# Graph attention layer, second layer: edge weights in one-hots made tile by tile on VectorE, rows summed as gathered, and the next group's logits made in the softmax chain's pauses

## The chip, the core and the metric

The kernel runs on one core of one Trainium2 chip. The metric is the device time of one execution in microseconds (us); lower is better. Engines are named as in the profile: PE (TensorE, with PEld its weight loads), DVE (VectorE), ACT (ScalarE), POOL (GpSimd), SP (SyncE, which here only issues transfers).

## What is computed

Two graph layers over 6250 nodes of 128 features and 206250 edges, sorted by destination. The second is the one that the change touches:

```python
ld = node_feats @ we_dst
ls = node_feats @ we_src
logit = ld[dst] + ls[src] + be
logit = jnp.where(logit >= 0, logit, NEG_SLOPE * logit)
m = jax.ops.segment_max(logit, dst, num_segments=N)
ev = jnp.exp(logit - m[dst])
denom = jax.ops.segment_sum(ev, dst, num_segments=N)
a = ev / denom[dst]
hv = node_feats @ w_proj + b_proj
msg = hv[src] * a[:, None]
c = jax.ops.segment_sum(msg, dst, num_segments=N)
```

`c` then goes through elu, two dense layers, a batch norm and a layer norm.

## The kernel before

The edges are cut into 1612 tiles of 128 (T). The first layer (L-numbers up to about 980) is left alone by the change; it ends about 2640 us into the span. Then a short stage writes the table `x1_tab` (a node's features, a one, and its source logit), and the second layer runs: 62 groups of 26 tiles (SC = 26, HC = 13), two groups to a pass of a hardware loop, with `q` the number of the group and `s = q % 2` its half of each double buffer.

For each group five things happen.

- POOL gathers the 26 tiles' source rows out of `x1_tab` into `G`, 128 rows of 528 bytes for each tile (L456). It runs two groups ahead: the slots of a half group are free again once their tiles have been read.
- SP loads for the group (`load_group`) the lists `mts`, the broadcast list `near` (832 KB), and 26 windows of 128 destination logits out of `ld_d`, one 512-byte transfer for each tile (L380) into `LW`. The 26 addresses come out of `base` by two register loads of 13 numbers (L241). SP starts on group q+2 when the softmax of group q has its `dif` (`after(sp, dif_ok, q - 1)` for group q).
- ACT turns `near` into one-hots `OH2` (L595, L601), and PE transposes `LW` (`tr_windows`, L800), which ACT spreads into `LWd` (L606). PE multiplies the two for each tile (`dst_logit`, L809), which picks each edge's destination logit into one row of PSUM; the source logits are added by one more matmul (L816).
- The softmax chain goes from there to and fro between ACT, DVE and PE (`low` L611, `lg`, two scans, a row through PE at L821, a scan, a column through PE at L825, `dif` L1080, Exp L619, transposed by PE at L832, L833, copied to `evr` by ACT at L623).
- The sums: ACT scales the rows of a tile by their weights (`Gs`, L631), DVE makes 0/1 one-hots of the destinations 13 tiles at a time (`EQ`, L1085), PE multiplies them into one of four PSUM banks (`sums`, L844), and DVE adds the result to the window of `cacc` where the tile's destinations lie, scaling what stood there (`sum_up`, L1094). DVE loads the 13 window addresses of half a group into registers ahead of tiles 0 and 13 (L241).

Each engine works its instructions off in the order in which they are written; what is waited for is written out by hand with semaphores. On PE, `tr_windows` of group q+1 stands inside the softmax chain of group q, three of its `dst_logit` behind the chain, and the other 23 alternate with the sums of q.

Of the kernel before, what the change touches and what calls it, by code (L numbers as in the profile page):

```python
# [7 lines left out]
F = 128  # L8
# [29 lines left out]
def build(nc, x, src, dst, W1, b1, W2, b2, W3, b3, we_dst, we_src, be, w_proj, b_proj,  # L38
# [19 lines left out]
    with ctx:  # L58
# [3 lines left out]
        def sem(name):  # L62
            return ctx.enter_context(nc.semaphore(name))
# [75 lines left out]
        EQ = [z([HC, 128]) for _ in range(2)]  # L139
        LWd = z([2, SC * SC])  # L140
        Gs = [z([128]) for _ in range(4)]
# [11 lines left out]
        lrow = [EQ[p].rearrange("p a b -> p (a b)")[0:1, 0:CH] for p in range(2)]  # L153
        lprod = [EQ[p][:, SB:2 * SB, :] for p in range(2)]
# [29 lines left out]
        eq_ok, gs_ok, t_mm, sum_ok = sem("eq_ok"), sem("gs_ok"), sem("t_mm"), sem("sum_ok")  # L184
# [229 lines left out]
        def _(pool):  # L414
# [68 lines left out]
            for q in range(PASSES * 2):  # L483
                for j in range(SC):
                    if j % HC == 0:
                        after(pool, gs_ok, (q - 2) * SC + j + HC)
                        after(pool, z_mm, q - 1)
                    gather(G[:, q % 2 * SC + j, :], x1_tab[:, :], q * SC + j).then_inc(rows_landed[q % 2], 16)
# [3 lines left out]
        def _(act):  # L492
# [115 lines left out]
            def weights(q, s, more):  # L608
                act.wait_ge(z_mm, q + 1)
                after(act, lg_ok, q)  # L610
                nc.scalar.mul(low[0:SC, :], bank[4 + s][0:SC, 0:T], SLOPE).then_inc(low_ok, 1)  # L611

                if more:
                    near_square(q + 1, 1 - s, 0)
                    near_hot(q + 1, 1 - s, 0)
                    spread_windows(q + 1, 1 - s)
                act.wait_ge(dif_ok, q + 1)
                after(act, ev_tr, q)
                nc.scalar.activation(exd[0:SC, :], dif[0:SC, :], ACT.Exp).then_inc(exp_ok, 1)  # L619
                act.wait_ge(ev_tr, q + 1)  # L620
                after(act, sum_ok, (q - 1) * SC)
                after(act, gs_ok, (q - 1) * SC)
                nc.scalar.copy(evr[:, s], bank[7][:, 0:2 * SC].rearrange("p (a t) -> p a t", a=2)).then_inc(ev_ok, 1)  # L623

            def scale_rows(q, s, j):
                t = q * SC + j
                u = (s * SC + j) % 4
                if j == 0:
                    act.wait_ge(ev_ok, q + 1)
                after(act, t_mm, t - 3)  # L630
                nc.scalar.activation(Gs[u], G[:, s * SC + j, 1:F + 1], ACT.Copy, scale=evr[:, s, 0, j:j + 1]).then_inc(gs_ok, 1)  # L631

            def second(i, last=False):
                for s in range(2):
                    q = i * 2 + s
                    more = not (last and s == 1)
                    weights(q, s, more)
                    for j in range(SC):
                        scale_rows(q, s, j)
                        if more and j == SC // 5:  # L640
                            near_square(q + 1, 1 - s, 1)
                        if more and j == 2 * (SC // 5):
                            near_hot(q + 1, 1 - s, 1)

            act.wait_ge(cleared, 3)
            spread_windows(0, 0)
            for c in range(2):
                near_square(0, 0, c)
                near_hot(0, 0, c)
# [43 lines left out]
        def _(pe):  # L693
# [118 lines left out]
            def softmax_mm(i, s, more):  # L812
                q = i * 2 + s

                pe.wait_ge(rows_landed[s], (i + 1) * (16 * SC))
# [12 lines left out]

                pe.wait_ge(exp_ok, q + 1)
                after(pe, ev_ok, q)  # L830
                settle(pe, "pe")
                nc.tensor.transpose(bank[7][:, 0:SC], exd[0:SC, 0:T], ident[0:SC, 0:SC])  # L832
                nc.tensor.matmul(bank[7][:, SC:2 * SC], exd[0:SC, T:T + 1].broadcast_to([SC, 128]), ident[0:SC, 0:SC],  # L833
                                 start=True, stop=True).then_inc(ev_tr, 1)

            def sums(q, s, j):

                t = q * SC + j
                u = (s * SC + j) % 4
                pe.wait_ge(gs_ok, t + 1)  # L840
                if j % HC == 0:
                    pe.wait_ge(eq_ok, 2 * q + j // HC + 1)
                after(pe, sum_ok, t - 3)
                nc.tensor.matmul(bank[u][:, 0:128], Gs[u], EQ[j // HC][:, j % HC, :], start=True, stop=True).then_inc(t_mm, 1)  # L844

            def second(i, last=False):
                for s in range(2):
                    q = i * 2 + s
                    more = not (last and s == 1)
                    softmax_mm(i, s, more)  # L850
                    if more:
                        for j in range(3):
                            dst_logit(q + 1, 1 - s, j)
                    for j in range(SC):
                        sums(q, s, j)
                        if more and j >= 3:
                            dst_logit(q + 1, 1 - s, j)

            tr_windows(0, 0)
# [39 lines left out]
        def _(dve):  # L899
# [182 lines left out]
            def columns(q, c):  # L1082

                after(dve, t_mm, (q - 1) * SC + (c + 1) * HC)
                v.tensor_tensor(EQ[c], iota_n[:, :].unsqueeze(1).broadcast_to([128, HC, 128]),  # L1085
                                relT[:, ds(q * SC + c * HC, HC)].unsqueeze(2).broadcast_to([128, HC, 128]), ALU.is_equal).then_inc(eq_ok, 1)
# [100 lines left out]
```

## Time and profile before

| what | value |
|---|---|
| median of 3 runs | 5921.0 us (5919.12 to 5925.38) |
| the profiled execution's own time | 5915.74 us |
| its span | 5913.9 us |
| mean granted TensorE clock | 0.71 of full speed |
| PE busy | 4111.8 us, 70% |
| DVE busy | 2319.1 us, 39% |
| ACT busy | 2065.1 us, 35% |
| POOL busy | 3181.6 us, 54% |

The span runs from the first to the last instruction. Shares of busy time are averages over both layers, and say little about which wait ends last in the second.

### The profile page before, as it was taken

The numbers are of one execution on the slowest core, as the hardware profiler recorded it, in microseconds if no ns is written. First come the engines' busy times: TensorE is split into PE (matmuls) and PEld (weight loads), VectorE is DVE, ScalarE is ACT, GpSimd is POOL, SyncE is SP. The second block draws the span as 40 slices with busy tenths as digits, with TensorE's granted clock in tenths as the row PEclk, the third lists the DMA queues.
The fourth block names the chain that finished last, engine by engine and source line by source line (L and its number), as shares of the span: only waits on it lengthen the run. The fifth ranks groups of instructions, "written<-read, shape, count | busy, mean of one in ns | idle before, by whom it ended". The sixth has DMA issues, their size and how long they took to land.

```text
span 5913.9 us, 96396 instructions
## 1 busy us (share of the span) xinstructions
PE 4111.8 (70%) x19691; PEld 2793.3 (47%) x19691; DVE 2319.1 (39%) x6315; ACT 2065.1 (35%) x3882; POOL 3181.6 (54%) x3273
## 2 busy tenths in 40 slices
PE   3677777777777777773666666666666666666676
PEld 2566666666666666661333333333333333333333
DVE  2344444444444444463333333333333333333335
ACT  1333333333333333343333333333333333333333
POOL 4666666666666666625555555555555555555540
PEclk8899999999999999996555555555555555555556
DMA  5444444444444444422222222222222222222210
GB/s 126 126 131 131 129 125 131 131 121 132 131 125 128 131 126 127 132 68 69 57 54 54 54 54 54 54 54 54 54 54 54 54 54 54 54 54 54 54 41 23
DMA packets 409332, 503.92 MB, mean 85 GB/s; under 512 B 101159, under 2 KB 330081, under 8 KB 409118
## 3 DMA queue, kind: packets, MB, share of 16 engines
q0 software_dynamic: 104832, 216.49, 15.0%
q1 hardware_dynamic: 301598, 284.83, 14.9%
q14 instruction: 196, 1.61, 0.1%
q10 hardware_dynamic: 2690, 0.73, 0.1%
q8 instruction: 16, 0.26, 0.0%
HBM read 486.41 MB, written 15.26 MB: 85 GB/s over the span
## 4 chain that ended last, share of the span: by engine, by line
PE 31%; another core or an unknown queue 30%; issue 18%; ACT 8%; DVEq 5%; DVE 4%; SPq 2%; ACTq 1%; DMA 1%; POOL 0%; POOLq 0%
PE bank L844 12%; PE bank L809 7%; PE bank L744 4%; PE bank L743 3%; ACT Z L537 3%; DVEq L241 3%; ACT Z L543 2%; ACT Z L553 2%; DVE Z L1094 1%; PE bank L765 1%; PE bank L750 1%; ACTq L196 1%; SPq L380 1%; DVE Z L1085 1%
## 5 line engine op out<-in xcount | busy, mean ns | idle before, releaser
L456 POOL DMA_INDIRECT G<-x_tab,srcT x1612 | 1604.7, 995 | 1426.1 <-ACT Z L631 966.7
L456 POOL DMA_INDIRECT G<-q_tab,srcT x1612 | 1524.8, 946 | 968.4 <-remote 477.7
L844 PE MATMUL bank<-Z 128*128 128x128 f32 x3224 | 1196.8, 487 | 660.1 <-DVE Z L1094 493.7
L844 PEld LDWEIGHTS bank<-Z 128*128 128x128 f32 x3224 | 787.0, 311 | 1212.9 <-DVE Z L1094 605.0
L1094 DVE SCALAR_TENSOR_TENSOR Z<-Z,evr,bank 128x128 f32 x1612 | 560.7, 348 | 1940.5 <-remote 837.3
L743 PE MATMUL bank<-ident,G 128*128 128x128 f32 x3224 | 723.7, 310 | 667.8 <-ACT Z L543 413.3
L631 ACT ACTIVATE Z<-G,evr 128x128 f32<-128x128 f32 x1612 | 579.7, 395 | 1524.3 <-remote 775.0
L809 PE MATMUL bank<-Z 128*26 128x128 f32 x3224 | 966.0, 410 | 25.2 <-issue 21.4
L980 DVE TENSOR_TENSOR accT<-accT,bank 128x128 f32 x1612 | 452.2, 281 | 1156.5 <-PE bank L765 688.0
L743 PEld LDWEIGHTS bank<-ident,G 128*128 128x128 f32 x3224 | 542.5, 211 | 741.7 <-issue 711.2
L548 ACT ACTIVATE Z<-bank 128x512 f32<-128x512 f32 x403 | 240.6, 597 | 1528.7 <-remote 1181.9
L744 PE MATMUL bank<-Z 128*128 128x128 f32 x3224 | 694.4, 301 | 0.0
L963 DVE TENSOR_TENSOR_SCAN Z<-Z,bank 128x512 f32<-128x512 bf16 x403 | 515.8, 1280 | 158.8 <-issue 134.0
L744 PEld LDWEIGHTS bank<-Z 128*128 128x128 f32 x3224 | 555.8, 216 | 0.0
L809 PEld LDWEIGHTS bank<-Z 128*26 128x26 f32 x3224 | 288.2, 133 | 352.8 <-issue 331.7
L750 PE MATMUL bank<-Z,W3s 128*128 128x512 f32 x806 | 445.4, 636 | 0.6 <-issue 0.5
L765 PE MATMUL bank<-Z 128*128 128x128 f32 x3224 | 427.0, 275 | 5.2 <-DVE accT L980 5.2
L765 PEld LDWEIGHTS bank<-Z 128*128 128x128 f32 x3224 | 392.6, 192 | 7.4 <-issue 3.5
L970 DVE TENSOR_SCALAR Z<-iota,endT 128x128 f32<-128x128 f32 x1612 | 352.3, 297 | 0.0
L756 PEld LDWEIGHTS bank<-ident,Z 128*128 128x128 f32 x1612 | 206.8, 144 | 230.7 <-issue 229.9
L537 ACT ACTIVATE Z<-Z,cols 128x512 bf16<-128x512 bf16 x403 | 294.0, 730 | 40.2 <-issue 40.2
L543 ACT ACTIVATE Z<-Z,ones 128x512 f32<-128x512 bf16 x403 | 287.0, 712 | 0.0
(153 smaller groups left out, 2338.9 us busy)
## 6 DMA issues: line engine op xcount, KB each, us to landing
Z<-p_tab SPq DMA_DIRECT2D x1612, 64.0 KB
Z<-meta SPq DMA_DIRECT2D x62, 896.0 KB
Z<-meta SPq DMA_DIRECT2D x62, 832.0 KB
Z<-meta SPq DMA_DIRECT2D x62, 768.0 KB
G<-q_tab,srcT POOLq DMA_INDIRECT x1612
G<-x_tab,srcT POOLq DMA_INDIRECT x1612
Z<-ld_d SPq DMA_DIRECT2D x1612, 0.5 KB
x_tab<-X SPq DMA_DIRECT2D x13, 264.0 KB, 2.1
```

What stands on the lines that cost most here:

```text
L456: return pool.indirect_dma_start(to, None, of, bass.IndirectOffsetOnAxis(ap=srcT[:, t:t + 1], axis=0))
L537: nc.scalar.activation(SQ[ring(g)], bc[:, 0, g * CH:(g + 1) * CH], ACT.Square, bias=neg_p).then_inc(dist_ok, 1)
L631: nc.scalar.activation(Gs[u], G[:, s * SC + j, 1:F + 1], ACT.Copy, scale=evr[:, s, 0, j:j + 1]).then_inc(gs_ok, 1)
L743: nc.tensor.matmul(o, G[:, g * GT + j, 0:F], ident[:, :], start=True, stop=False)
L744: last = nc.tensor.matmul(o, Pwin[:, g * GT + j, :], OH[ring(g)][:, j * 128:(j + 1) * 128], start=False, stop=True)
L750: nc.tensor.matmul(bank[2 + g % 2][:, :], W3s[:, :], M1[ring(g)], start=True, stop=True).then_inc(v_mm, 1)
L765: last = nc.tensor.matmul(bank[6 + g % 2][:, j * 128:(j + 1) * 128], STs[ring(g)][:, j * 128:(j + 1) * 128], EOH[ring(g)][:, j, :], start= ...
L809: nc.tensor.matmul(bank[4 + s][0:SC, 0:T], LWd[:, s, j * SC:(j + 1) * SC], OH2[j // HC][:, j % HC * T:(j % HC + 1) * T], start=(j == 0), s ...
L844: nc.tensor.matmul(bank[u][:, 0:128], Gs[u], EQ[j // HC][:, j % HC, :], start=True, stop=True).then_inc(t_mm, 1)
L963: v.tensor_tensor_scan(out=S[ring(g)], data0=bc[:, 1, g * CH:(g + 1) * CH], data1=bank[2 + g % 2][:, :], initial=NEG if first else S[ring( ...
L980: v.tensor_tensor(win, win, bank[6 + g % 2][:, j * 128:(j + 1) * 128], ALU.add).then_inc(acc_ok, 1)
L1094: v.scalar_tensor_tensor(out=win, in0=win, scalar=evr[:, s, 1, j:j + 1], in1=bank[(s * SC + j) % 4][:, 0:128], op0=ALU.mult, op1=ALU.add). ...
```

## The change

In the second layer `EQ`, `Gs` and ACT's `scale_rows` are gone. DVE makes for each tile one array `EW[u]` in one instruction (`weigh`): it compares the numbers 0 to 127 with the edge's destination and multiplies by the edge's weight. PE takes the gathered rows `G` as they are and `EW[u]` in `sums`; POOL waits for those matmuls (`t_mm`) instead of for ACT. DVE makes the first three `EW` ahead of its address load, and then one ahead of each `sum_up`.

PE makes 6, 2, 7 and 4 of the next group's `dst_logit` behind the chain's four visits to PE; the seven left stand behind each third sum. The windows, `near` squares and one-hots are made a group earlier: ACT does those of group q+2 behind `evr` of group q, and PE transposes the windows of q+2 behind the first sum of group q. SP's `load_group` is not touched.

```diff
-                        after(pool, gs_ok, (q - 2) * SC + j + HC)
+                        after(pool, t_mm, (q - 2) * SC + j + HC)
...
-                if more:
-                    near_square(q + 1, 1 - s, 0)
-                    near_hot(q + 1, 1 - s, 0)
-                    spread_windows(q + 1, 1 - s)
                 act.wait_ge(dif_ok, q + 1)
...
+                if more:
+                    spread_windows(q + 2, s)
+                    for c in range(2):
+                        near_square(q + 2, s, c)
+                        near_hot(q + 2, s, c)
...
+                dst_logits(6)
...
+                dst_logits(2)
...
-                if more:
-                    tr_windows(q + 1, 1 - s)
+                dst_logits(7)
...
+                dst_logits(4)
...
-                pe.wait_ge(gs_ok, t + 1)
-                if j % HC == 0:
-                    pe.wait_ge(eq_ok, 2 * q + j // HC + 1)
+                pe.wait_ge(ew_ok, t + 1)
                 after(pe, sum_ok, t - 3)
-                nc.tensor.matmul(bank[u][:, 0:128], Gs[u], EQ[j // HC][:, j % HC, :], start=True, stop=True).then_inc(t_mm, 1)
+                nc.tensor.matmul(bank[u][:, 0:128], G[:, s * SC + j, 1:F + 1], EW[u], start=True, stop=True).then_inc(t_mm, 1)
...
                     for j in range(SC):
                         sums(q, s, j)
-                        if more and j >= 3:
-                            dst_logit(q + 1, 1 - s, j)
+                        if j == 0 and not last:
+                            pe.wait_ge(ev_ok, q + 1)
+                            tr_windows(q + 2, s)
+                        if more and j % 3 == 2:
+                            for k in rest:
+                                dst_logit(q + 1, 1 - s, k)
+                                break
...
+            def weigh(q, s, j):
+
+                t = q * SC + j
+                u = (s * SC + j) % 4
+                if j == 0:
+                    dve.wait_ge(ev_ok, q + 1)
+                after(dve, t_mm, t - 3)
+                v.tensor_scalar(EW[u], iota_w, relT[:, ds(t, 1)], evr[:, s, 0, j:j + 1], ALU.is_equal, ALU.mult).then_inc(ew_ok, 1)
...
-                    columns(q, 0)
+                    for j in range(3):
+                        weigh(q, s, j)
                     for j in range(SC):
                         if j % LD == 0:
                             here = bases(mybir.EngineType.DVE, q * SC + j, LD)
+                        if j + 3 < SC:
+                            weigh(q, s, j + 3)
                         sum_up(q, s, j, here)
-                        if j == 1:
-                            columns(q, 1)
```

PE in the loop before, from the source logits of a group (L816) on: the window transpose L800 of the next group waits for its transfers (`lw_in`) between the chain's second and third visit.

```order
L816 MATMUL bank<-ident,G 26x128 [waits rows_landed1]
L818 ISA
L196 ISA [waits sc_ok]
L821 MATMUL bank<-ident,Z 1x26 [waits run_ok]
L822 ISA
L196 ISA [waits run_ok]
L825 MATMUL bank<-ones,run 26x1 [waits cr]
L797 ISA
L196 ISA [waits lw_in0]
L800 MATMUL bank<-ident,Z 128x26 [waits lw_ok]
L829 ISA
L196 ISA [waits exp_ok]
```

PE in the loop after the change, from the last visit of the chain on (L826, L827 are L832, L833 of before; L795 is `dst_logit`, L838 `sums`, L786 the window transpose).

```order
L826 MATMUL bank<-ident,Z 128x26 [waits lw_ok]
L827 MATMUL bank<-ident,Z 128x26
L795 MATMUL bank<-Z 26x128 x4
L836 ISA
L196 ISA [waits ew_ok]
L838 MATMUL bank<-Z,G 128x128 [waits sum_ok]
L848 ISA
L783 ISA [waits ev_ok]
L196 ISA [waits lw_in0]
L786 MATMUL bank<-ident,Z 128x26 [waits lw_ok]
L836 ISA
L196 ISA [waits ew_ok]
```

The transpose, and its wait for the transfers, has moved from inside the chain to behind the first sum, and 25 sums stand behind it.

DVE after the change, two tiles of the sums (L1086 is `weigh`, L1094 `sum_up`); before, the three rows L1092, L196, L1094 ISA and the L1094 on `Z` are all that there is for a tile.

```order
L196 ISA
L1086 ISA [waits t_mm]
L1086 TENSOR_SCALAR Z<-iota,relT,evr 128x128
L1092 ISA
L196 ISA [waits t_mm]
L1094 ISA [waits sum_ok]
L1094 SCALAR_TENSOR_TENSOR Z<-Z,evr,bank 128x128
```

A tile has gone from four rows of DVE to seven.

## Rows read from the trace of the kernel before

**Rows 1.** The page: busy us of each engine (share of the span) xinstructions.

```profile
PE 4111.8 (70%) x19691; PEld 2793.3 (47%) x19691; DVE 2319.1 (39%) x6315; ACT 2065.1 (35%) x3882; POOL 3181.6 (54%) x3273
```

**Rows 2.** Windows, second layer: stretch, length, busy us (x), PEclk, DMA share, GB/s.

```profile
2700.00:5700.00 3000.00, 2033.64 (x6861) 1122.88 (x6861) 901.43 (x2268) 995.12 (x2041) 1587.23 (x1595) 0.52 0.21 55
```

**Rows 3.** The Exp L619: durations in ns, first and last start.

```profile
L619 ACT ACTIVATE Z<-Z x62: 306/310/312, 2789.2 to 5764.4; 26x129 f32<-26x129 f32 x62
```

**Rows 4.** Timeline of ACT, Exp of two groups: start us, length us.

```profile
4049.72 0.31 ACT L619 ACTIVATE Z<-Z 26x129 f32<-26x129 f32 x1 [0.44 <-issue]
...
5722.15 0.31 ACT L619 ACTIVATE Z<-Z 26x129 f32<-26x129 f32 x1 [0.23 <-DVE Z L1080]
```

**Rows 5.** Waits in the second layer: us in total, times, longest.

```profile
DVE Z L1094 <- remote: 837.3, 147, 7.5
```

**Rows 6.** Timeline of DVE, sums of one group.

```profile
4061.97 0.35 DVE L1094 SCALAR_TENSOR_TENSOR Z<-Z,evr,bank 128x128 f32 x1 [0.16 <-DVE Z L1094]
4062.48 0.35 DVE L1094 SCALAR_TENSOR_TENSOR Z<-Z,evr,bank 128x128 f32 x1 [0.16 <-DVE Z L1094]
...
4069.34 0.35 DVE L1094 SCALAR_TENSOR_TENSOR Z<-Z,evr,bank 128x128 f32 x1 [0.93 <-PE bank L844]
4070.62 0.35 DVE L1094 SCALAR_TENSOR_TENSOR Z<-Z,evr,bank 128x128 f32 x1 [0.93 <-PE bank L844]
4074.10 0.35 DVE L1094 SCALAR_TENSOR_TENSOR Z<-Z,evr,bank 128x128 f32 x1 [3.13 <-issue]
4078.34 0.35 DVE L1094 SCALAR_TENSOR_TENSOR Z<-Z,evr,bank 128x128 f32 x1 [3.89 <-PE bank L844]
4084.73 0.35 DVE L1094 SCALAR_TENSOR_TENSOR Z<-Z,evr,bank 128x128 f32 x1 [6.05 <-remote]
```

**Rows 7.** Timeline of POOL, first and last gather of a run of 13.

```profile
4065.93 0.94 POOL L456 DMA_INDIRECT G<-x_tab,srcT  x1 [8.63 <-ACT Z L631]
...
4080.91 0.94 POOL L456 DMA_INDIRECT G<-x_tab,srcT  x1 [0.30 <-issue]
```

**Rows 8.** Windows with and without gathers, columns as in rows 2.

```profile
4059.00:4065.00 6.00, 5.73 (x18) 3.17 (x18) 4.40 (x9) 5.34 (x10) 0.00 (x0) 0.50 0.01 1
...
4067.20:4072.10 4.90, 4.90 (x16) 2.46 (x16) 1.04 (x3) 1.61 (x4) 3.75 (x4) 0.50 0.24 56
...
4068.00:4084.00 16.00, 10.66 (x34) 5.34 (x32) 1.74 (x5) 1.83 (x5) 10.50 (x12) 0.50 0.23 52
```

**Rows 9.** Timeline of PE at the start of the second layer.

```profile
2745.23 0.27 PE L809 MATMUL bank<-Z 128*26 128x128 f32 x1 [1.92 <-issue]
2748.04 0.37 PE L809 MATMUL bank<-Z 128*26 128x128 f32 x1 [2.54 <-issue]
```

**Rows 10.** Timeline of SP, loads of one group.

```profile
4053.47 0.02 SPq L375 DMA_DIRECT2D Z<-meta  x1
...
4057.86 5.45 SPq L380 DMA_DIRECT2D Z<-ld_d  x13
...
4066.48 18.36 SPq L380 DMA_DIRECT2D Z<-ld_d  x13
```

**Rows 11.** Timeline of SP, start of the second layer.

```profile
2704.09 0.34 SPq L375 DMA_DIRECT2D Z<-meta  x1
...
2706.26 8.83 SPq L380 DMA_DIRECT2D Z<-ld_d  x15
```

**Rows 12.** Timeline of PE, end of the sums and softmax chain.

```profile
4043.60 0.80 PE L844 MATMUL bank<-Z 128*128 128x128 f32 x2
...
4047.05 0.24 PE L821 MATMUL bank<-ident,Z 26*1 26x26 f32 x2 [1.67 <-DVE Z L1061]
...
4050.90 1.48 PE L809 MATMUL bank<-Z 128*26 128x128 f32 x6
```

**Rows 13.** Issues: KB each, median us from issue to landing.

```profile
out<-Z SPq DMA_DIRECT2D x12, 256.0 KB, 2.0
```

**Rows 14.** Timeline of DVE in the first layer: four one-hots in a row.

```profile
1486.93 0.87 DVE L970 TENSOR_SCALAR Z<-iota,endT 128x128 f32<-128x128 f32 x4
```

More of the change, by code:

```diff
@@ L138, in build @@
         OH2 = [z([HC * T]) for _ in range(2)]
-        EQ = [z([HC, 128]) for _ in range(2)]
+        lrows = [z([SB * 2, 128]) for _ in range(2)]
         LWd = z([2, SC * SC])
-        Gs = [z([128]) for _ in range(4)]
+        EW = [z([128]) for _ in range(4)]
         LW = z([2, 128])
@@ L152, in build @@
         stg = [sb(f"stg{i}", [128, CH]) for i in range(2)]
-        lrow = [EQ[p].rearrange("p a b -> p (a b)")[0:1, 0:CH] for p in range(2)]
-        lprod = [EQ[p][:, SB:2 * SB, :] for p in range(2)]
+        lrow = [lrows[p].rearrange("p a b -> p (a b)")[0:1, 0:CH] for p in range(2)]
+        lprod = [lrows[p][:, SB:2 * SB, :] for p in range(2)]
         nrm = [OH2[p].rearrange("p (a b) -> p a b", a=HC)[:, 0:SB, :] for p in range(2)]
@@ L183, in build @@
             "sq2_a", "oh2_ok", "z_ld", "z_mm", "low_ok", "lg_ok", "sc_ok", "last_tr", "run_ok", "run_tr", "cr", "dif_ok", "exp_ok", "ev_tr", "ev_ok"))
-        eq_ok, gs_ok, t_mm, sum_ok = sem("eq_ok"), sem("gs_ok"), sem("t_mm"), sem("sum_ok")
+        ew_ok, t_mm, sum_ok = sem("ew_ok"), sem("t_mm"), sem("sum_ok")
         y_ok, c_mm, mm_ok, ex_ok, ctx_ok, h1_mm, h1_ok, h2_mm, h2_ok, bn_ok = (sem(n) for n in (
@@ L621, in weights @@
                 after(act, sum_ok, (q - 1) * SC)
-                after(act, gs_ok, (q - 1) * SC)
+                after(act, ew_ok, (q - 1) * SC)
                 nc.scalar.copy(evr[:, s], bank[7][:, 0:2 * SC].rearrange("p (a t) -> p a t", a=2)).then_inc(ev_ok, 1)
[L625 to L631, printed above, removed]
+                if more:
[3 more added lines that the diff above has]
+                        near_hot(q + 2, s, c)
             def second(i, last=False):
                 for s in range(2):
[L635 to L643, printed above, removed]
-            act.wait_ge(cleared, 3)
[L646 to L649, printed above, removed]
+                    weights(i * 2 + s, s, not last)
+            act.wait_ge(cleared, 3)
+            for q in range(2):
+                spread_windows(q, q)
+                for c in range(2):
+                    near_square(q, q, c)
+                    near_hot(q, q, c)
             second(0)
@@ L813, in softmax_mm, with dst_logits @@
                 q = i * 2 + s
+                ahead = iter(range(SC))
+                def dst_logits(n):
+                    if more:
+                        for _ in range(n):
+                            dst_logit(q + 1, 1 - s, next(ahead))
                 pe.wait_ge(rows_landed[s], (i + 1) * (16 * SC))
                 nc.tensor.matmul(bank[4 + s][0:SC, 0:T], G[:, s * SC:(s + 1) * SC, F + 1], ident[:, :], start=False, stop=True).then_inc(z_mm, 1)
+                dst_logits(6)
                 pe.wait_ge(sc_ok, 3 * q + 1)
@@ L825, in softmax_mm @@
                 nc.tensor.matmul(bank[6][0:SC, 64:65], run[0:1, s, 0:SC], ones[0:1, 0:1], start=True, stop=True).then_inc(run_tr, 1)
-                if more:
-                    tr_windows(q + 1, 1 - s)
+                dst_logits(7)
                 pe.wait_ge(exp_ok, q + 1)
                 after(pe, ev_ok, q)
+                after(pe, lw_ok, q + 1)
                 settle(pe, "pe")
@@ L834, in softmax_mm @@
                                  start=True, stop=True).then_inc(ev_tr, 1)
+                dst_logits(4)
+                return ahead
             def sums(q, s, j):
@@ L849, in second @@
                     more = not (last and s == 1)
-                    softmax_mm(i, s, more)
-                    if more:
-                        for j in range(3):
-                            dst_logit(q + 1, 1 - s, j)
+                    rest = softmax_mm(i, s, more)
                     for j in range(SC):
                         sums(q, s, j)
-                        if more and j >= 3:
-                            dst_logit(q + 1, 1 - s, j)
-            tr_windows(0, 0)
+                        if j == 0 and not last:
[5 more added lines that the diff above has]
+                                break
+            for q in range(2):
+                tr_windows(q, q)
             for j in range(SC):
```

4 lines of the change are left out of this document (removed).

## The prediction

> **What bounds the kernel now.** I read the page first. PE is busy for 70% of the span [rows 1], but that is no bound: in the second layer the granted clock is 0.52, the 1.2 GHz level, and PE is busy for 2034 of 3000 us [rows 2]. So the question is one of waits. The layer repeats with a period that two rows give: the Exp runs once for each group, first at 2789.2 and for group 60 at 5722.15 [rows 3, 4], so a group takes 2933 / 60 = 48.9 us.
>
> The view of the waits then has its largest entries on DVE, "remote", 837 us [rows 5], and ACT has the like. The timeline shows what these are. While POOL's gathers do not move (1 GB/s), DVE adds a tile each 0.51 us where it is catching up [rows 6, 8]. A run of 13 gathers starts at 4065.93 and moves 52 GB/s; up to 4070.62 the sums still go at PE's pace, 1.28 us for a tile, and then come at 4074.10, 4078.34, 4084.73, and fast again from there [rows 6, 7, 8]. PE had issued its matmuls on time; what came late was their completion, 6.4 us for a tile with some nine PE instructions, or 0.7 us an instruction. At the start of the layer a `dst_logit` (two weight loads, two matmuls) comes each 2.8 us, 0.7 us an instruction again [rows 9]. SP shows the same: 13 window loads in 5.45 us with no gather moving, 13 in 18.36 us when one is [rows 10]. I take this as a rule of this kernel: from the first gather of a run of 13 until 4084.5, 18.6 us later, an engine that has used up a reserve of about 30 instructions goes on at 0.7 us for each. The reserve I read from PE: from 4067.2, where the rows begin to move, to 4072.1 it had 16 matmuls and 16 weight loads [rows 8] and, by the program's order, a few register instructions, of which seven in the 4.9 us went at 0.7 us each.
>
> A rule bears on the reading. The Trainium skill, "NOTIFIC — the notification-queue block", section 7.1, says that the block that writes the records of instructions holds producers back when its internal FIFOs fill. By it the slow stretches might exist only while profiling, and the timed runs would be shorter by 10 us or so a group, near 5921 - 62 x 10 = 5300 us. The profiled execution took 5915.74 us and the timed runs 5921.0, so I keep the stretches in both versions; the sum needs only these rows.
>
> **The change part by part.** Time zero of a group is E, the start of its predecessor's last sum (4043.60 [rows 12]).
>
> *Removed:* ACT's 26 scalings and DVE's two `EQ`. ACT was not late for anything but the same completions; no gain of its own. One `dst_logit` less stands between the last sum and the source logits, under 0.6 us.
>
> *The chain:* E to the Exp is 4049.72 - 4043.60 = 6.1 us now [rows 4, 12]. Six `dst_logit` ahead of L821 at 0.43 us each (4050.90 to about 4052.2 for three [rows 12]) occupy PE until about E + 3.5, where L821 started before (4047.05). They cost nothing; the next two fit as well. The 7 and 4 delay `evr` by some 1 us, which the wait below hides. I keep 6.1.
>
> *The wait that is new:* `tr_windows(q + 2)` now stands behind the first sum of group q and waits for loads that SP begins only when `dif` of group q is made, at the Exp. Before, it stood in group q + 1, some 48 us later. Behind it on PE queue 25 sums; for these wait DVE, and POOL's next gathers. What SP needs from the Exp on, X: the first window load at 4057.86 - 4049.72 = 8.1 us [rows 4, 10]. The second half of the gathers starts 0.8 us after E, so the slow stretch lasts until E + 19.4 = X + 13.3; until there loads come each 2.1 us (three instructions), at 8.1, 10.2 and 12.3. Ten more at 5.45 / 13 = 0.42 us bring X + 17.5. The second register load makes a gap of 4066.48 - (4057.86 + 5.45) = 3.2 us, the other 13 take 12 x 0.42 = 5.0: last issue near X + 25.9. Landing takes 2.0 us [rows 13] (a larger transfer, but no row has a small one), the transpose 0.3. PE resumes at R = E + 6.1 + 28.2 = E + 34.3. `near` (832 KB) is issued ahead and lands meanwhile.
>
> *The sums after R:* they are DVE's. A `weigh` is the neighbour of L970, of which four take 0.87 us, 0.2 us each [rows 14]; a `sum_up` comes each 0.51 us [rows 6]. Together 0.7 us for a tile; the bounds are 0.51 (the `weigh` in the gap) and 0.9 (seven instructions at SP's fast 0.13 us each). PE needs about 0.43 us and a third of a `dst_logit`, less. `weigh` is three tiles ahead, so the 13th sum completes at R + 1.2 + 8 x 0.7 + 0.8 = R + 7.7 = g, when POOL starts the next 13 gathers. DVE goes on to its second register load, 2.9 us as its idle time of 3.13 us shows [rows 6], over at g + 4.5. Its reserve of 30 lasts at 7 instructions in 0.7 us (less 1.4 given back a us) for 3.5 us, five tiles, to g + 8.0. Then a tile costs 7 x 0.7 = 4.9 us until g + 18.6: two tiles. The last three `weigh` take 2.1 us: last sum at g + 20.7.
>
> *The sum:* 34.3 + 7.7 + 20.7 = 62.7 us for a group, against 48.9. Sixty groups have the wait (the last two do not): 60 x 13.8 = +828 us. At the start both groups' windows are waited for, about +13 us; the last two groups gain some 3 us together. 5915.7 + 828 + 10 = 6754 in the profiled execution's terms; the median of the runs shown lies 5 us above it: 6760 us.
>
> **The rivals.** (1) *The sums escape the slow stretch:* DVE's reserve is refilled fast enough, or only PE, whose row count falls from about ten to seven for a tile, is held. Then the last sum is at R + 1.2 + 21 x 0.7 + 2.9 = R + 18.8, the second run of gathers follows the first at once and slows SP for longer: R is 3.5 us later, the group 56.6 us, +462 us, about 6390. For it: DVE was prompt until 4070.62. Against it: PE was not, with a like number of instructions for a us.
>
> (2) *The chain is slowed too:* DVE enters it with its reserve spent. Some 20 instructions of it at 0.7 us put the Exp up to 13 us later, but SP, then past the gathers, needs only 2.2 us to its first window load after `mts` [rows 11] and 0.42 each; R is about 4 us later, the group 66.7 us, about 7000. With 0.9 us for a tile it is 70, about 7200.
>
> (3) *Faster:* the loads come at SP's fast pace from the Exp on: first at X + 2.8 (as at 2704.09 to 2706.26 [rows 11], and 0.6 to start), last at X + 16.5, landed at X + 18.5, R = E + 24.9, and the sums also escape: 24.9 + 18.8 = 43.7 us, -5.2 x 60, about 5610. It decides at 48.9: if the sums take 18.8, R may be E + 30 at most. Against it: 26 gathers at 1.25 us move for 32 us of each group and both SP and the sums have to miss them. That the wait is met at once is no case: SP cannot start ahead of `dif`.
>
> **How the numbers follow.** The forecast (6600 to 6900) has 0.45, rival 1 0.2, rival 2 0.22, dearer still 0.05, rival 3 0.06, near no change 0.02. The likeliest gives 6760. The range 6350 to 7150 takes in rival 1 and most of rival 2 and leaves out under 2 in 10. A change under 0.2%, 12 us, is what a measurement of this kernel cannot tell from none. Slower has 0.92, same 0.02, faster 0.06.
>
> **What the profile after would show.** Exps about 63 us apart; PE idle for over 20 us behind one sum in each group, ended by a transfer and followed by the transpose; SP's 26 window loads ending just ahead of it; POOL idle while PE is; then a quick run of sums, some 0.7 us apart, a few late ones while the gathers move, and quick ones again. ACT's busy time falls by some 580 us and nothing comes of it. The prediction is wrong if SP's loads of group q + 2 are in before the first sum of group q is done, or if the loads take well under 20 us from the Exp.

## The result and the profile after

The changed kernel takes 6713.29 us (median of 8 runs, 6709.51 to 6717.79), the kernel before beside it 5922.02 us (8 runs, 5918.93 to 5926.78): ratio 1.1335, 95% interval 1.1323 to 1.1348. It is slower by 791 us; 839 were forecast, 6760 us with a range of 6350 to 7150.

First the page of the kernel after, busy us of each engine, against [rows 1]:

```profile
PE 3608.9 (54%) x19691; PEld 2726.2 (41%) x19691; DVE 2573.2 (38%) x7803; ACT 1519.6 (23%) x2270; POOL 3099.8 (46%) x3273
```

ACT has lost 546 us of work and PE 503, and the kernel is slower: no engine's sum of work was the bound. The second layer, columns as in [rows 2], and its Exps, as in [rows 3]:

```profile
2700.00:6500.00 3800.00, 1543.51 (x6888) 1058.84 (x6888) 1148.49 (x3711) 477.71 (x492) 1511.01 (x1599) 0.62 0.17 43
```

```profile
L614 ACT ACTIVATE Z<-Z x62: 310/310/312, 2799.3 to 6547.1; 26x129 f32<-26x129 f32 x62
```

The second layer starts 10 us later, and its 61 steps from Exp to Exp take 3747.8 us, 61.4 each, against (5764.4 - 2789.2) / 61 = 48.8 before [rows 3]. So 773 of the 791 us lie in these steps. The granted clock has not fallen (0.62 against 0.52): PE is less busy, not slower.

The waits of the second layer, against [rows 5]:

```profile
POOL G L456 <- PE bank L838: 1837.4, 119, 58.2
...
ACT evr L618 <- remote: 710.8, 60, 13.4
PE bank L786 <- DMA Z<-ld_d: 671.7, 58, 12.2
```

The last row is the new wait, once in each group; POOL waits for the sums behind it (the first), and DVE with it. One group (its Exp at 4647.39), PE first, with the last sums of the group ahead and of its own:

```profile
4637.48 2.13 PE L838 MATMUL bank<-Z,G 128*128 128x128 f32 x6 [2.98 <-DVE Z L1086]
4639.54 0.63 PE L808 MATMUL bank<-ident,G 128*26 128x128 f32 x2
...
4648.03 0.21 PE L826 MATMUL bank<-ident,Z 26*128 26x26 f32 x1 [0.45 <-ACT Z L614]
...
4659.76 0.79 PE L838 MATMUL bank<-Z,G 128*128 128x128 f32 x2 [10.31 <-DVE Z L1086]
4672.71 0.27 PE L786 MATMUL bank<-ident,Z 26*128 26x26 f32 x1 [12.16 <-DMA Z<-ld_d]
...
4701.47 0.79 PE L838 MATMUL bank<-Z,G 128*128 128x128 f32 x2 [0.19 <-DVE Z L1086]
```

One sum at 4659.76, then nothing for 12.16 us until the windows are in, then 25 sums. Ahead of that one sum PE had already been idle for 10.31 us: the weights `evr` came late (the second of the three waits above). SP in the same group, against [rows 10]:

```profile
4652.04 0.01 SPq L375 DMA_DIRECT2D Z<-meta  x1
...
4657.69 13.63 SPq L380 DMA_DIRECT2D Z<-ld_d  x26
```

The first window load stands 10.3 us behind the Exp, the last ends at 23.9, and the transpose starts at 25.3. POOL, the start of the next run of gathers, against [rows 7], and the sums of DVE behind the wait, against [rows 6]:

```profile
4680.77 0.94 POOL L456 DMA_INDIRECT G<-x_tab,srcT  x1 [24.96 <-PE bank L838]
```

```profile
4674.04 0.35 DVE L1094 SCALAR_TENSOR_TENSOR Z<-Z,evr,bank 128x128 f32 x1 [11.73 <-PE bank L838]
...
4681.68 0.35 DVE L1094 SCALAR_TENSOR_TENSOR Z<-Z,evr,bank 128x128 f32 x1
...
4685.42 0.35 DVE L1094 SCALAR_TENSOR_TENSOR Z<-Z,evr,bank 128x128 f32 x1
...
4692.86 0.35 DVE L1094 SCALAR_TENSOR_TENSOR Z<-Z,evr,bank 128x128 f32 x1 [2.37 <-issue]
...
4698.54 0.35 DVE L1094 SCALAR_TENSOR_TENSOR Z<-Z,evr,bank 128x128 f32 x1 [3.06 <-remote]
...
4702.88 0.35 DVE L1094 SCALAR_TENSOR_TENSOR Z<-Z,evr,bank 128x128 f32 x1 [0.16 <-DVE Z L1094]
```

Twelve tiles in 7.6 us (one of the thirteen had gone ahead of the wait), 0.64 us each where nothing holds them; the register load with the next tile, 3.7; four more quick tiles, the last of them 1.35 us behind the one before; two that come 4.2 and 5.7 us behind the one before, while the gathers move; and quick ones again from 4698.54, 17.8 us after the gathers' start.

### The profile page after: what moved, and what is told of

Read it like the earlier page. It is cut to its first block, busy times and chain, and to the rows that moved or that the text cites. A ratio compares the mean times of both kernels' runs of the same rounds, so it can differ in the third digit from the quotient of the medians.

```text
span 6703.7 us, 97648 instructions
## 1 busy us (share of the span) xinstructions
PE 3608.9 (54%) x19691; PEld 2726.2 (41%) x19691; DVE 2573.2 (38%) x7803; ACT 1519.6 (23%) x2270; POOL 3099.8 (46%) x3273
## 4 chain that ended last, share of the span: by engine, by line
issue 42%; SPq 16%; another core or an unknown queue 15%; PE 13%; ACT 7%; DVE 2%; DVEq 2%; ACTq 1%; DMA 1%; POOL 0%; POOLq 0%
SPq L380 8%; SPq L241 4%; PE bank L730 4%; PE bank L729 3%; ACT Z L537 3%; PE bank L838 2%; ACT Z L543 2%; ACT Z L553 2%; SPq L375 1%; SPq L376 1%; PE bank L736 1%; PE bank L751 1%; ACTq L196 1%; PE bank L795 1%
## 5 line engine op out<-in xcount | busy, mean ns | idle before, releaser
L456 POOL DMA_INDIRECT G<-x_tab,srcT x1612 | 1523.3, 945 | 2299.9 <-PE bank L838 1837.4
L838 PE MATMUL bank<-Z,G 128*128 128x128 f32 x3224 | 926.3, 421 | 1387.4 <-DVE Z L1086 1042.4
L838 PEld LDWEIGHTS bank<-Z,G 128*128 128x128 f32 x3224 | 668.4, 278 | 1660.5 <-issue 1394.1
L1086 DVE TENSOR_SCALAR Z<-iota,relT,evr 128x128 f32<-128x128 f32 x1612 | 575.1, 361 | 1308.1 <-ACT evr L618 763.8
L1094 DVE SCALAR_TENSOR_TENSOR Z<-Z,evr,bank 128x128 f32 x1612 | 561.2, 348 | 1083.8 <-PE bank L838 780.6
L730 PE MATMUL bank<-Z 128*128 128x128 f32 x3224 | 695.1, 301 | 0.0
L795 PE MATMUL bank<-Z 128*26 128x128 f32 x3224 | 641.3, 344 | 0.0
L730 PEld LDWEIGHTS bank<-Z 128*128 128x128 f32 x3224 | 556.3, 216 | 0.0
L786 PE MATMUL bank<-ident,Z 26*128 26x26 f32 x62 | 16.8, 272 | 789.5 <-DMA Z<-ld_d 727.0
L751 PE MATMUL bank<-Z 128*128 128x128 f32 x3224 | 428.1, 276 | 5.2 <-DVE accT L977 5.2
L795 PEld LDWEIGHTS bank<-Z 128*26 128x26 f32 x3224 | 361.8, 129 | 140.2 <-issue 61.1
L601 ACT ACTIVATE Z<-Z,ones 128x1664 f32<-128x1664 bf16 x124 | 208.5, 1682 | 924.7 <-remote 614.6
L751 PEld LDWEIGHTS bank<-Z 128*128 128x128 f32 x3224 | 393.1, 192 | 7.8 <-issue 3.5
L786 PEld LDWEIGHTS bank<-ident,Z 26*128 26x128 f32 x62 | 10.9, 175 | 806.4 <-issue 806.4
```

The lines of the kernel that those rows point to most:

```text
L456: return pool.indirect_dma_start(to, None, of, bass.IndirectOffsetOnAxis(ap=srcT[:, t:t + 1], axis=0))
L730: last = nc.tensor.matmul(o, Pwin[:, g * GT + j, :], OH[ring(g)][:, j * 128:(j + 1) * 128], start=False, stop=True)
L751: last = nc.tensor.matmul(bank[6 + g % 2][:, j * 128:(j + 1) * 128], STs[ring(g)][:, j * 128:(j + 1) * 128], EOH[ring(g)][:, j, :], start= ...
L795: nc.tensor.matmul(bank[4 + s][0:SC, 0:T], LWd[:, s, j * SC:(j + 1) * SC], OH2[j // HC][:, j % HC * T:(j % HC + 1) * T], start=(j == 0), s ...
L838: nc.tensor.matmul(bank[u][:, 0:128], G[:, s * SC + j, 1:F + 1], EW[u], start=True, stop=True).then_inc(t_mm, 1)
L1086: v.tensor_scalar(EW[u], iota_w, relT[:, ds(t, 1)], evr[:, s, 0, j:j + 1], ALU.is_equal, ALU.mult).then_inc(ew_ok, 1)
```

## Experiments

All twelve ran apart from the comparison above; the kernel before takes 5769 to 5788 us beside them, so times are compared as ratios. The expectations of `early_loads`, `weigh_only`, `logits_only` and `nogather_after` were still written in us against 5921, so for these four a ratio is also given times 5921. "Group" is the distance of the first and last Exp over 61, from the row of each kernel that answers to [rows 3].

| kernel | median us | ratio (95%) | group us |
|---|---|---|---|
| before_again | 5785.8 (one run) | | 47.1 |
| early_loads | 6019.6 | 1.0422 (1.0404 to 1.0439) | 50.8 |
| weigh_only | 6018.7 | 1.0419 (1.0401 to 1.0436) | 51.2 |
| logits_only | 6411.9 | 1.1106 (1.1087 to 1.1124) | 57.2 |
| nogather_after | 5611.0 | 0.9716 (0.9697 to 0.9736) | 44.0 |
| nogather_before | 4575.1 | 0.7932 (0.7917 to 0.7948) | 27.3 |
| early_nogather | 4784.3 | 0.8295 (0.8279 to 0.8312) | 30.5 |
| early_8 | 5989.3 | 1.0384 (1.0366 to 1.0401) | 50.2 |
| pauses | 5941.3 | 1.0308 (1.0290 to 1.0326) | 49.5 |
| early_lean | 5894.9 | 1.0186 (1.0169 to 1.0203) | 48.7 |
| early_8_lean_hoist | 6007.4 | 1.0380 (1.0363 to 1.0398) | 50.6 |
| hoist | 5843.9 | 1.0095 (1.0079 to 1.0112) | 48.1 |

### The wait for the windows taken away

SP waits for `dif` ahead of `mts` alone, and issues `near` and the windows first, so that they are in a group earlier:

```
-    after(sp, dif_ok, q - 1)
     after(sp, sq2_a, 2 * (q - 1))
     after(sp, lw_tr, q - 1)
-    sp.dma_start(mts[s][0:SC], ...)
     sp.dma_start(near[:, s, :], ...)
     (26 window loads)
+    after(sp, dif_ok, q - 1)
+    sp.dma_start(mts[s][0:SC], ...)
```

> The changed kernel, but SP no longer holds back a group's near list and 26 window loads for the dif of the group two ahead of it; only the mts load still waits for it. The window loads of a group then start a whole group earlier, and the transpose behind the first sum should find them landed. Theory (the new wait costs the time): PE's idle time behind the first sum goes, and with it 60 times (61.9 - P). What P becomes is set by the slow stretches: gathers move for some 35 of each group's us, PE and DVE have about 290 and 230 instructions a group, and I expect 45 to 53 us a group, 5700 to 6200 us in all. Rival (the sums themselves are what got dearer, with seven DVE instructions for a tile): the time stays above 6500.

The ratio is 1.042 (6171 us against 5921) where the changed kernel has 1.1335, the group 50.8 us, both as expected. Two thirds of the loss (9.1 of 13.4 points) go with the wait alone. What is left shows on PE and ACT, Exp at 4030.94:

```profile
4029.47 1.71 PE L795 MATMUL bank<-Z 128*26 128x128 f32 x14
4031.59 0.21 PE L826 MATMUL bank<-ident,Z 26*128 26x26 f32 x1 [0.41 <-ACT Z L614]
...
4045.06 0.79 PE L838 MATMUL bank<-Z,G 128*128 128x128 f32 x2 [12.04 <-DVE Z L1086]
4045.78 0.30 PE L786 MATMUL bank<-ident,Z 26*128 26x26 f32 x1
```

```profile
4030.94 0.31 ACT L614 ACTIVATE Z<-Z 26x129 f32<-26x129 f32 x1 [4.78 <-issue]
4044.06 0.20 ACT L618 COPY evr<-bank 128x52 f32<-128x52 f32 x1 [12.80 <-remote]
```

The windows' transpose follows the first sum at once. But PE had run its transposes of the edge weights at 4031.59, and ACT sees them done at 4044.06. POOL shows what the end of this wait is tied to, the first gather of a run of 13:

```profile
4025.48 0.94 POOL L456 DMA_INDIRECT G<-x_tab,srcT  x1 [6.06 <-PE bank L838]
```

`evr` is copied 18.6 us after it, and over the groups of this kernel the distance is 18.6 us in the mean, in the changed kernel 18.8. That is the length of the slow stretch in the prediction (18.6 us from the first gather).

### Each half of the change alone

`weigh_only` is the kernel before with `weigh` and the unscaled rows (SP's order, windows and target logits as before); `logits_only` is the changed kernel with the old `scale_rows` and `EQ` (ACT's work on the next windows and lists then stands between its scalings):

```
 weigh_only                                   logits_only
-  Gs[u] = G * evr  (ACT)                     -  weigh (DVE), G as it is (PE)
-  EQ, 13 tiles at a time (DVE)               +  Gs[u] = G * evr  (ACT)
+  EW[u] = (iota == relT) * evr  (DVE)        +  EQ, 13 tiles at a time (DVE)
```

> The kernel before with one part of the change: one-hots with weights made on DVE tile by tile, rows summed as gathered, no EQ and no scaling on ACT. The logits, windows and near lists stay where they were. Theory: no new wait, PE's instructions for a tile stay about ten, so the group stays within 1.5 us of 48.9 and the time within 5850 to 6000 us. Rival (dearer DVE work is the cause): well above 6200 us.

> The changed kernel with the old sums put back (ACT scales the rows, DVE makes EQ 13 tiles at a time); the windows, near lists and logits stay where the change puts them. Theory: the new wait is all here, so PE idles behind the first sum as in the changed kernel, and the group takes 58 to 63 us, 6500 to 6750 us in all. Rival (DVE work is the cause): near 5920 us.

`weigh_only` has 1.042, which would be 6169 us against 5921, and I had expected almost no change (5850 to 6000). `logits_only` has 1.111, which would be 6576 us, as expected, with a group of 57.2 us just under the expected 58 to 63. Their excesses add up to 15.3 points, those of the whole change are 13.4: both halves are slower by themselves, and they hide little of each other. What `weigh` costs shows on DVE of `weigh_only`, behind an Exp at 4031.3:

```profile
4037.24 0.35 DVE L1076 TENSOR_SCALAR Z<-iota,relT,evr 128x128 f32<-128x128 f32 x1 [3.05 <-issue]
4038.49 0.35 DVE L1084 SCALAR_TENSOR_TENSOR Z<-Z,evr,bank 128x128 f32 x1 [0.91 <-remote]
...
4044.08 0.35 DVE L1084 SCALAR_TENSOR_TENSOR Z<-Z,evr,bank 128x128 f32 x1 [4.95 <-remote]
```

DVE is again held for some 5 us for one tile while the gathers move. And POOL now waits for the 13th matmul (`t_mm`) instead of the 13th scaling, which ran ahead of it: in groups of this trace the second gathers start 22 to 24 us after the Exp, in the kernel before 16 us after it [rows 4, 7], and 15.5 in the mean of `before_again`. How the 4.2% divide among the held instructions, the later gathers and the code fetch described at the end was not measured.

### The gathers left out

`nogather_after`, `nogather_before` and `early_nogather` leave out the second layer's gathers beyond the first two groups; the sums then use old rows.

```
-  for q in range(PASSES * 2):
+  for q in range(2):
-  pe.wait_ge(rows_landed[s], (i + 1) * (16 * SC))
+  pe.wait_ge(rows_landed[s], 16 * SC)
```

> The changed kernel without the second layer's gathers beyond the first two groups: 60 of 62 groups sum rows that are two groups' only, so the computation is cut short. Theory (an engine goes on at 0.7 us for an instruction while gathers move, once its reserve is spent): nothing is slow any more, the window loads come at 0.4 us from the start, the sums take 0.7 us each without late ones, and a group takes 42 to 46 us, 5500 to 5750 us in all. Rival (the late completions come from something else, such as the transfers of SP or a count of instructions): a group stays at 60 us or loses only the few us of faster loads.

> The kernel before, with the second layer's gathers left out beyond the first two groups (the sums then use old rows). Theory G (all slow stretches belong to the gathers): sums go at TensorE's 1.28 us throughout, 26 of them with some 8 us of chain make 41 us a group against 46 to 49, ratio 0.91 to 0.94, and the changed kernel without gathers (0.972) is then still slower than this by 3 to 6%, the wait for the window loads. Theory N (the stretches have another source): ratio near 1.00.

> Early loads, with the second layer's gathers left out beyond the first two groups. With neither the wait for the windows nor the slow stretches, a group is the chain (5.5 us to the Exp, 2 to evr) and 26 tiles at 0.65 us with one register load of 3.7 us, 28 to 31 us: about 4800 us, 4700 to 5000, ratio 0.82 to 0.87. If something else of the changed order costs (TensorE's interleaved target logits, SyncE's 26 loads), the group stays over 35 us, ratio over 0.90.

Windows of the kernel before on this chip, and of the same without gathers, columns as in [rows 2]:

```profile
3000.00:5500.00 2500.00, 1791.86 (x5996) 985.83 (x5995) 791.74 (x2000) 867.54 (x1783) 1365.31 (x1370) 0.52 0.22 56
```

```profile
3000.00:4400.00 1400.00, 1142.84 (x5839) 695.25 (x5839) 773.36 (x1950) 858.80 (x1746) 0.00 (x0) 0.87 0.09 32
```

`before_again` has groups of 47.1 us, near the expected 46 to 47. Without the gathers they are 27.3: the gathers cost the kernel before 19.9 us a group (2876.1 less 1665.2 us over the 61 steps, 1211 in all), though POOL alone issues them. The ratio that I expected, 0.91 to 0.94, takes only the held instructions away; it is 0.793. The granted clock is then 0.87, near the upper of the two levels, and the matmuls themselves shorten: by the two rows above PE is busy for 33.8 us of a group with gathers and for 22.3 without, 11.5 of the 19.9 us. The same removal gives the changed kernel some 17 us a group (its ratio falls from 1.1335 to 0.9716) and the one with early loads 20.3. Without any gather the new wait still costs 44.0 - 30.5 = 13.5 us a group, and the remaining change 30.5 - 27.3 = 3.2. So the wait is not made by the gathers, and neither are the last 3.2 us. Beside the kernel before, likewise without gathers, the changed kernel is 23% slower (5611.0 against 4575.1) where I had expected 3 to 6%. For `nogather_after` the group of 44.0 us was expected (42 to 46), and its ratio times 5921, 5753 us, lies 3 us above the range. The forecast of 4800 us for `early_nogather`, made from DVE's 0.65 us a tile, held (4784).

### TensorE's completions

Two kernels move target logits about. `early_8` is `early_loads` with the 7 and the 4 target logits of the chain's end moved behind the sums. `pauses` is the kernel before with early loads and old sums, but 8 target logits in the first two pauses of the chain in place of the 3 ahead of the first sum and some between sums. It also moves the windows' transpose behind the 24th sum, and a part of ACT's work on windows and lists a group ahead:

```
 early_8                                      pauses
-  dst_logits(7)   (before L826)              +  dst_logits(6)   (behind z_mm)
-  dst_logits(4)   (behind L827)              +  dst_logits(2)   (behind last_tr)
-  if more and j % 3 == 2:                    -  3 target logits ahead of sum 0
+  if more and 1 <= j:                        +  one behind each of 18 sums
```

> Early loads, and the 7 and 4 target logits that stood in the third pause and behind the source transposes go one behind each sum instead. In the profile with early loads evr was copied 11 to 13 us after the Exp, against 1.5 before the change, with 7 target logits (28 instructions) ahead of the transposes while gathers moved. Theory P (these logits are the price): evr comes at 1.5 to 3 us again, the group falls from 51.0 to 45 to 49 us, the ratio from 1.042 to 0.98 to 1.02. Theory W (the weigh and sum pair of VectorE, seven instructions a tile in the slow stretch, is the price): the first sums stay where they were, 10 us or more after the Exp, and the ratio stays at 1.03 to 1.05.

> The kernel before with old sums and scalings, its windows and neighbours loaded a group earlier, and 8 target logits in the first two pauses of the softmax chain in place of the 3 ahead of the first sum and 5 of those between sums. Theory: TensorE saves 8 x 0.85 us among the sums and up to 8 us of slow instructions ahead of the first; a group 4 to 8 us shorter, ratio 0.92 to 0.96. Rival: the stretches in which gathers move set the group, and what is saved ahead of them is waited for in them; ratio 0.98 to 1.01.

In `early_8` evr is there 1.5 us after the Exp, as theory P had it:

```profile
4022.77 0.31 ACT L614 ACTIVATE Z<-Z 26x129 f32<-26x129 f32 x1 [4.47 <-issue]
4024.31 0.20 ACT L618 COPY evr<-bank 128x52 f32<-128x52 f32 x1 [1.23 <-PE bank L826]
```

yet the ratio only goes from 1.042 to 1.038, as theory W had it: of the 11 us that evr gains, 0.5 us a group arrive. The sums are held in its place, and the target logits now stand between them. `pauses` is slower than before by 3%, against my theory and above the rival's 0.98 to 1.01 too, though its last sum stands 39.3 us after the Exp in the mean, in place of 42.4. On its DVE the chain is torn twice:

```profile
3992.98 0.12 DVE L1076 COPY run<-run 1x1 f32<-1x1 f32 x1
3996.44 0.26 DVE L1079 TENSOR_TENSOR_SCAN run<-rows,run,bank 1x26 f32<-1x26 f32 x1 [3.35 <-remote]
...
3999.70 0.15 DVE L1084 TENSOR_TENSOR carry<-bank,Z 26x1 f32<-26x1 f32 x1 [2.82 <-remote]
```

and its PE shows what it waited for:

```profile
3991.08 1.73 PE L813 MATMUL bank<-Z 128*26 128x128 f32 x12
3992.99 0.20 PE L832 MATMUL bank<-ident,Z 26*1 26x26 f32 x2 [0.17 <-issue]
3993.12 0.62 PE L813 MATMUL bank<-Z 128*26 128x128 f32 x4
3996.95 0.18 PE L837 MATMUL bank<-ones,run 1*26 1x1 f32 x2 [3.21 <-issue]
```

The column of L832 is through by 3993.2 and DVE goes on at 3996.44. PE has issued 12 cheap matmuls ahead of it and 4 behind, a gather run has begun at 3989.03, and the completion comes late. Low to Exp is 9.7 us here (3991.41 to 4001.14 on ACT), 4.3 in the kernel before on this chip (3930.07 to 3934.35), whose gathers start ahead of its chain too, at 3924.56, but which has no target logit in the chain. In the mean of all groups low to Exp is 10.5 us against 4.2. That the logits do it is read from this trace; no run had the kernel before with early loads alone, so the 3% are those of the whole edit.

### VectorE's share: fewer instructions, an earlier register load

`early_lean` is `early_loads` with one wait less in `weigh`, which `sum_up` of the tile before has made already. `hoist` is the kernel before with DVE alone reordered; `early_8_lean_hoist` is `early_8` with both edits for its own form. `before_again` is the kernel before, for its profile.

```
 early_lean                                   hoist
-  after(dve, t_mm, t - 3)                    +  here = bases(DVE, q * SC, LD)   (ahead of softmax)
   v.tensor_scalar(EW[u], ...)                   softmax(i, s)
                                              -  columns(q, 0)
                                              +  columns(q + 1, 0)   (behind the 21st sum)
```

> The kernel before, unchanged, for its profile on the chip of these comparisons, where it takes 5770 us in place of 5921. If only the chip differs, the groups of the second layer are 46 to 47 us here, with the same slow stretches, and the start of the second layer is 20 to 30 us earlier.

> Early loads, and weigh without its own wait for t_mm, which VectorE's preceding sum has waited for already: two instructions and register steps fewer for each tile. Every kernel with weigh has groups that alternate by 4 to 5 us (28.5 and 32.8 without gathers), four 8 KB packets on the instruction queue in each pass of two groups, and 428 instructions on VectorE in a pass against 283 before. Theory F (VectorE's loop no longer stays in its instruction store and is fetched again in each pass): with some 376 instructions the alternation and the packets go, the group falls from 51.0 to 48 to 49 us, ratio 1.00 to 1.02. If it is still too long, the packets stay and the ratio is 1.03. Rival (the alternation is the two buffers' own): it stays whatever the packets do.

> The kernel before; VectorE alone is reordered: it loads the 13 window addresses of a group's first half ahead of the softmax chain instead of behind it (2.9 us, while it waits for TensorE and ScalarE), and builds the first half's EQ behind the 21st sum of the group before. Theory: the first sum, 9.2 us after the Exp now, comes at 4 to 6 us, the whole train of sums and the second gathers follow, the group is 3 to 5 us shorter, ratio 0.94 to 0.97. Rival: the stretch in which gathers move ends 9 us after the Exp whatever stands in it, and the sums are held until then; ratio 0.99 to 1.00.

> The changed kernel with early loads, 8 target logits in the first two pauses and the others among the sums, weigh without its own wait, and the first 13 window addresses loaded ahead of the chain. If code fetch and the register load ahead of the first sum are what is left, the group falls from 50.6 by 2 and by 3 us, ratio 0.97 to 0.99. If the pair of weigh and sum in the slow stretch is what is left, ratio 1.01 to 1.03.

`early_lean` gains 2.4 points over `early_loads`, 2 us a group, by 26 fewer waits and their register steps in each group (376 recorded instructions on DVE in two groups against 428). The 8 KB packets and the groups that alternate stayed (46 and 52 us). So its ratio, 1.019, lies in the range of theory F (1.00 to 1.02) by luck: the cause that F names did not act, F was left untested, and for packets that stay I had expected 1.03. The other evidence is below. `hoist`, expected at 0.94 to 0.97, shows the rival, if 1% above its range: DVE has its addresses and its `EQ`, and stands idle all the same.

```profile
3912.76 0.28 DVE L1080 TENSOR_TENSOR Z<-Z 26x128 f32<-26x128 f32 x1
3922.16 0.35 DVE L1094 SCALAR_TENSOR_TENSOR Z<-Z,evr,bank 128x128 f32 x1 [9.11 <-remote]
```

```profile
3915.75 1.98 PE L844 MATMUL bank<-Z 128*128 128x128 f32 x8
3917.65 0.40 PE L809 MATMUL bank<-Z 128*26 128x128 f32 x2
3922.56 0.80 PE L844 MATMUL bank<-Z 128*128 128x128 f32 x2 [4.50 <-DVE Z L1094]
```

The first four sums run from 3915.75 to 3917.7; DVE goes on with the first at 3922.16, and PE itself gets no further before it. ACT's next scaling, which waits for the same matmul, starts at 3921.9. The gathers of this group had started at 3902.86, so the first held completion comes free 19 us after them, as above. The register load lay under this and was worth nothing. The group is 0.9 us longer than in `before_again`, and groups of 46.7 and 49.8 us alternate. The load now stands ahead of the chain's first step on DVE, and there it costs something, more in every second group:

```profile
3909.39 0.28 DVE L1057 TENSOR_TENSOR Z<-bank,Z 26x128 f32<-26x128 f32 x1 [1.50 <-issue]
...
3959.19 0.28 DVE L1057 TENSOR_TENSOR Z<-bank,Z 26x128 f32<-26x128 f32 x1 [3.01 <-issue]
```

Low to Exp is 4.8 and 6.4 us in turn, 4.2 in `before_again`. In `early_8_lean_hoist` the leaner `weigh` gives nothing back either (50.6 us against 50.2), and its ratio of 1.038 lies above both expectations. PE's target logits between the sums set the pace there: three in four sums follow the one before by 1.28 us.

No version beat the kernel before; `hoist`, 0.95% slower, came nearest.

## Why the prediction was right

**The new wait.** Right, and the largest part. Taking it away alone turns +13.35% into +4.2%.

**R, the end of the wait.** Predicted 34.3 us after E (the start of the last sum of the group ahead): the chain 6.1, and 28.2 from the Exp until PE resumes. PE resumes at 4672.96, behind the transpose, 25.6 after the Exp. The loads came late first (10.3 for 8.1, as `mts` was late) and quicker then: all 26 in 13.63 us, where I had 17.8, since the stretch of moving gathers ended earlier against the Exp. The term is 2.6 us too large (its own parts, 17.5, 3.2 and 5.0, also make 25.7 and not 25.9 for the last load). The chain was too small: 4647.39 less the last sum's start, 4637.48 + 2.13 - 0.8 = 4638.8, is 8.6 us in this group, and 4708.19 - 4701.47 = 6.7 in the next. The 2 us more in every second group are code fetch (below), which I had not foreseen. The two errors nearly cancel, and that they do is luck.

**g, the 13th sum.** Predicted R + 7.7; POOL starts at 4680.77, R + 7.8. DVE's tile is 0.64 to 0.69 us against 0.7.

**The slow sums.** Predicted 20.7 us from g to the last sum: five quick tiles behind the register load, two at 4.9 us, and the last three. Measured 4701.47 - 4680.77 = 20.7, with five ones of which four are quick and the last takes 1.35 us, tiles of 4.2 and 5.7 us, and a quick rest. Rival 1, the sums that escape, is out. The whole is 8.6 + 25.6 + 7.8 + 20.7 = 62.7 in this group and 61.4 in the mean, against 62.7.

**"They cost nothing", the target logits in the pauses.** Right in size here only because the wait behind them is longer. The sentence that the 7 and 4 delay evr by some 1 us failed: ACT waits 710.8 us in 60 groups for it, 11.8 each, "remote". In `early_loads`, where the wait is gone, this stands in the open, and in the group of `pauses` shown, the chain with the first 6 and 2 is 5.4 us longer as well. Rival 2 had the mechanism (held instructions in the chain) but on DVE; it sits in PE's completions. The late `evr` also broke one sign in the list of what the profile would show: PE is idle for 12.16 us behind the one sum and not for over 20, because that sum itself came only 12.4 us after the Exp.

**ACT's relief.** Predicted to bring nothing, by 580 us of busy time; 546 went, and nothing came. But "no gain of its own" missed a loss: `weigh_only` is 4.2% slower. In it DVE, whose reserve the sums need, has seven instructions a tile, and POOL is let go 7.5 us later than by ACT's scaling (23.0 us after the Exp against 15.5).

**The reason for the slow stretches.** I kept them in both versions; that was right. That they belong to the gathers was read from coincidence in time; `nogather_before` and `nogather_after` show it, as they vanish with them. From the Trainium skill, "NOTIFIC — the notification-queue block", section 7.1 (a block that writes records holds its producers back when it fills), I had drawn that the timed runs might be shorter than the profiled one. They are not: 5785.79 us for the run with the profile, 5788.18 for the median without. What holds the completions back is open; no run here could take the records away.

## What to carry to other kernels

A wait moved forward in an engine's queue is paid by everything behind it, so ask when the load it waits for can start at all: here at the Exp, with 25 sums queued behind. An idle engine is not free either: with cheap matmuls in the pauses of a chain the completions of the chain's own matmuls came 3 us late at a time, so look at when the next engine goes on, not at when the matmul ran. In a step that repeats for each tile, count register steps and waits too; 26 redundant waits a group were worth 2.4 points. And before something is moved out of a wait, ask what ends it: `early_8` and `hoist` moved work within a stretch whose end was set by the gathers; the first gained 0.5 us a group, the second nothing.

## What the runs showed of the hardware

**Gathers cost the other engines.** 26 indirect gathers a group cost 19.9 us of 47.1: instructions of PE, DVE, ACT and SP are held back while they move, and the granted clock is lower (0.52 against 0.87).

**A completion can come 3 to 12 us after the matmul.** The rows of `early_loads`, `pauses` and `hoist` above show it, always with a run of gathers moving and with several matmuls issued just ahead. Where the wait lasts to the end of the stretch, it ends at much the same distance from the first of 13 gathers, whatever is held: in the mean 18.8 us for `evr` in the changed kernel, 18.6 in `early_loads`, 19.3 for the first sum in `hoist`, 17.4 for the held sums of `weigh_only`.

**A longer loop body fetches its code again.** In every kernel with `weigh`, groups alternate, by some 4.3 us in `early_nogather` (28.5 and 32.8). Its DVE ends a pass with the first row and begins the next pass with the second; the third and fourth are the same place within a pass, between its two groups:

```profile
3549.05 0.35 DVE L1094 SCALAR_TENSOR_TENSOR Z<-Z,evr,bank 128x128 f32 x1 [0.15 <-DVE Z L1094]
3552.21 0.28 DVE L1054 TENSOR_TENSOR Z<-bank,Z 26x128 f32<-26x128 f32 x1 [2.82 <-issue]
```

```profile
3518.92 0.35 DVE L1094 SCALAR_TENSOR_TENSOR Z<-Z,evr,bank 128x128 f32 x1 [0.16 <-DVE Z L1094]
3519.39 0.28 DVE L1054 TENSOR_TENSOR Z<-bank,Z 26x128 f32<-26x128 f32 x1
```

The other part of the 4.3 us is not fetch: the register load ahead of a group's first sum ends sooner in the first group of a pass than in the second (1.16 and 3.06 us in the rows below); why, no run shows.

```profile
3499.23 0.35 DVE L1086 TENSOR_SCALAR Z<-iota,relT,evr 128x128 f32<-128x128 f32 x1 [1.16 <-PE bank L838]
...
3528.99 0.35 DVE L1086 TENSOR_SCALAR Z<-iota,relT,evr 128x128 f32<-128x128 f32 x1 [3.06 <-issue]
```

The instruction queue of the kernel before and of the kernel after has on its page:

```profile
q14 instruction: 196, 1.61, 0.1%
```

```profile
q14 instruction: 342, 2.80, 0.1%
```

The 146 packets more are about five for each of 30 passes, and in the DMA records of `early_nogather` two of them start within 3.5 us of the jump back. Every kernel with `weigh` and all its gathers has 342 or 343 of them, those without it 196 to 198. DVE has 283 recorded instructions in a pass before and 428 after; 376 still fetch. The Trainium skill, "Runtime: NRT & Kernel Launch", section "Instruction fetch mechanics", says that a taken branch whose target has left the two-page window of the instruction store forces a fetch before execution goes on; the trace agrees, with its 2.8 us. Half of that, 1.4 us a group, is over a third of the 3.6 us that `early_loads` still loses; this share is worked out from the row and not shown by a run, since no run had `weigh` in a short enough loop.
